# Attention turns of a fused token and text stage: the next turn's first two scores and maxima issued inside the text's down product

### What is the reference?

```python
# tokens, for each batch element (alpha and gamma mix the two attentions)
qkv_ecg_intra = _attn(proj(ecg, w1), proj(ecg, w2), proj(ecg, w3), scale)
qkv_ecg_inter = _attn(proj(ecg, w4), proj(pcg, w5), proj(pcg, w6), scale)
ecg_out = qkv_ecg_inter + alpha * qkv_ecg_intra
...
# text, for each of 4 layers
h = layer_norm(x, ln1_g[l], ln1_b[l])
...
x = x + ctx @ Wo[l] + bo[l]
h2 = layer_norm(x, ln2_g[l], ln2_b[l])
x = x + jax.nn.gelu(h2 @ W1[l] + b1[l], approximate=False) @ W2[l] + b2[l]
...
h = concatenate([tokens, text], axis=1)
h = h + linear_attention(layernorm(h))
h = h + experts(attention(layernorm(h)))
```

### What does the change do?

On TensorE the scores of units 0 and 1 of the next turn go between the first two and the last two texts of the down product, and the value projection of the next turn follows the down product at the end of the turn. Inside a turn the scores of unit n+1 are issued in step n, ahead of the turn of unit n-1, so that scores run one unit sooner; the turn of the text's first normalisation moves behind the values of its step. On VectorE the maxima of units 0 and 1 of the next turn come ahead of the text's residual, and the maximum of unit 2 comes ahead of the normalisation in step 1. On ScalarE the first exponential of the next turn comes ahead of the two copies of the projected values, at the end of the turn. For the first turn all this is done ahead of the loop, and there the value projection and the two scores no longer wait for the text's setup.

```diff
--- before.py
+++ after.py
@@ -659,14 +659,14 @@
                 for k, bank in enumerate((BANK_Q, BANK_K)):
                     pe.matmul(ps[:, bank, :], w_qk[:, k, :, :].rearrange("p a r -> p (a r)"), xT[:, :], start=True, stop=True).then_inc(S["proj_full"], 1)
 
-            def tok_project_v(b):
-                pe.wait_ge(S["out_done"], nth(b, UNITS, 1))
-                for half in range(2):
-                    for t in range(2):
-                        tile_ = 2 * half + t
-                        mm = pe.matmul(ps[:, BANK_V + half, t * 256:(t + 1) * 256], xT[:, tile_ * P:(tile_ + 1) * P],
-                                       w_tv[:, :], start=True, stop=True)
-                    mm.then_inc(S["proj_full"], 1)
+            def tok_project_v(b, half):
+                if half == 1:
+                    pe.wait_ge(S["out_done"], nth(b, UNITS, 1))
+                for t in range(2):
+                    tile_ = 2 * half + t
+                    mm = pe.matmul(ps[:, BANK_V + half, t * 256:(t + 1) * 256], xT[:, tile_ * P:(tile_ + 1) * P],
+                                   w_tv[:, :], start=True, stop=True)
+                mm.then_inc(S["proj_full"], 1)
 
             def tok_scores(b, n):
                 i, a = divmod(n, 4)
@@ -682,7 +682,6 @@
                 pe.wait_ge(S["prob_ready"], nth(b, UNITS, n + 1))
                 if n == 0:
                     pe.wait_ge(S["va_ready"], nth(b, 1, 1))
-                    pe.wait_ge(S["vb_ready"], nth(b, 1, 1))
                 else:
                     pe.wait_ge(S["probT_ready"], nth(b, UNITS, n))
                 for j in range(TT):
@@ -692,6 +691,8 @@
             def tok_values(b, n):
 
                 a = n % 4
+                if n == 0:
+                    pe.wait_ge(S["vb_ready"], nth(b, 1, 1))
                 pe.wait_ge(S["probT_ready"], nth(b, UNITS, n + 1))
                 pe.wait_ge(S["out_done"], nth(b, UNITS, n + 1))
                 for j in range(TT):
@@ -773,23 +774,18 @@
                 for j in range(KT):
                     pe.matmul(ps[:, BANKS_UP[j], 0:SEQ4], w_1[:, j * P:(j + 1) * P], hT[:, :], start=True, stop=True).then_inc(S["tx_f1"], 1)
 
-            def txt_down(l):
+            def txt_down(l, texts):
                 pe.wait_ge(S["tx_g"], nth(l, KT, KT))
                 pe.wait_ge(S["w2_loaded"], nth(l, 16, 16))
-                for b in range(BATCH):
+                for b in texts:
                     for j in range(KT):
                         mm = pe.matmul(ps[0:TXT, BANK_TY, b * D:(b + 1) * D], gact[:, j, b * TXT:(b + 1) * TXT],
                                        w_2[:, j, :], start=(j == 0), stop=(j == KT - 1))
-                mm.then_inc(S["tx_f2"], 1)
+                return mm
 
             def first_loop_turn(t, last=False):
 
-                tok_project_v(t)
                 for n in range(UNITS + 2):
-                    if n < UNITS:
-                        tok_scores(t, n)
-                    if n == AT_TURN1:
-                        txt_turn_norm(t, 1)
                     if n == AT_PROJECT:
                         txt_project(t)
                     if n in AT_VALUES:
@@ -811,6 +807,8 @@
                         mm.then_inc(S["l_wT"], 1)
                     if n == AT_TURN2:
                         txt_turn_norm(t, 2)
+                    if 1 <= n < UNITS - 1:
+                        tok_scores(t, n + 1)
                     if 1 <= n <= UNITS:
                         tok_turn(t, n - 1)
                     if n == UNITS + 1 and not last:
@@ -826,12 +824,21 @@
                         transpose(ps[:, BANK_XT, 2 * P:2 * P + NVEC[1]], vrow_f[:, :], NVEC[1]).then_inc(S["l_wT"], 1)
                     if n >= 2:
                         tok_values(t, n - 2)
+                    if n == AT_TURN1:
+                        txt_turn_norm(t, 1)
                     if n in AT_TURN:
                         txt_turn_probs(t, AT_TURN.index(n), 1)
                     if n == AT_UP:
                         txt_up(t)
                     if n == AT_DOWN:
-                        txt_down(t)
+                        txt_down(t, range(0, 2))
+                        if not last:
+                            for k in range(2):
+                                tok_scores(t + 1, k)
+                        txt_down(t, range(2, BATCH)).then_inc(S["tx_f2"], 1)
+                        if not last:
+                            for k in range(2):
+                                tok_project_v(t + 1, k)
 
             pe.wait_ge(S["const_pool"], 2)
             tok_turn_x(0)
@@ -841,6 +848,10 @@
             pe.wait_ge(S["const_pool"], 3)
             pe.wait_ge(S["params"], 16 * N_PARAMS)
             transpose(ps[:, 7, 0:NVEC[0]], vrow[:, :], NVEC[0]).then_inc(S["setup_psum"], 1)
+            for k in range(2):
+                tok_project_v(0, k)
+            for k in range(2):
+                tok_scores(0, k)
             pe.wait_ge(S["setup_done"], 1)
             with pe.Fori(0, BATCH - 1) as t:
                 first_loop_turn(t)
@@ -1276,9 +1287,10 @@
 
             def first_loop_turn(t, last=False):
                 for n in range(UNITS + 2):
-                    if n < UNITS:
+                    if 3 <= n < UNITS:
                         tok_max(t, n)
                     if n == AT_NORM1:
+                        tok_max(t, 2)
                         normalise(t, 1)
                     dve.drain()
                     if 1 <= n <= UNITS:
@@ -1320,6 +1332,9 @@
                     dve.bn_aggr(mv5[:, i, :], st5[:, 0, i, :])
                 dve.drain()
                 dve.tensor_copy(mv_l[:, bass.ds(t * TILES, TT), :], mv5[:, 0:TT, :]).then_inc(S["stat_tok"], 1)
+                if not last:
+                    for k in range(2):
+                        tok_max(t + 1, k)
                 txt_residual(t, "tx_f2", 2)
                 norm_stats(t, 3)
 
@@ -1348,6 +1363,8 @@
             dve.tensor_tensor(tx[:, :, :], tx[:, :, :], pos[:, :].unsqueeze(1).broadcast_to([TXT, BATCH, D]), ALU.add)
             dve.drain().then_inc(S["setup_done"], 1)
             norm_stats(0, 1)
+            for k in range(2):
+                tok_max(0, k)
             with dve.Fori(0, BATCH - 1) as t:
                 first_loop_turn(t)
             first_loop_turn(BATCH - 1, last=True)
@@ -1707,13 +1724,13 @@
                     act.wait_ge(S["proj_full"], nth(b, 5, k + 2))
                     act.activation(high[:, :], ps[:, bank, :], ACT.Copy).then_inc(S["qk_high"], 1)
 
+            def tok_copy_v(b, half):
+                act.wait_ge(S["proj_full"], nth(b, 5, 4 + half))
+                act.activation(v_tok[:, 2 * half:2 * half + 2, :], ps[:, BANK_V + half, :], ACT.Copy).then_inc(S["vb_ready" if half else "va_ready"], 1)
+
             def first_loop_turn(t, last=False):
-                act.wait_ge(S["proj_full"], nth(t, 5, 4))
-                act.activation(v_tok[:, 0:2, :], ps[:, BANK_V, :], ACT.Copy).then_inc(S["va_ready"], 1)
-                act.wait_ge(S["proj_full"], nth(t, 5, 5))
-                act.activation(v_tok[:, 2:4, :], ps[:, BANK_V + 1, :], ACT.Copy).then_inc(S["vb_ready"], 1)
                 for n in range(UNITS + 2):
-                    if n < UNITS:
+                    if 1 <= n < UNITS:
                         tok_exp(t, n)
                     if n == AT_PROJECT:
                         act.wait_ge(S["tx_q"], nth(t, 1, 1))
@@ -1738,6 +1755,9 @@
                         txt_gelu(t)
                     if n == UNITS + 1 and not last:
                         tok_high(t + 1)
+                        tok_exp(t + 1, 0)
+                        for k in range(2):
+                            tok_copy_v(t + 1, k)
                     if n == UNITS + 1 and last:
                         act.wait_ge(S["l_wT"], 2)
                         act.activation(w_lT[:, 4 * P:6 * P], ps[:, BANK_Q, 0:2 * P], ACT.Copy)
@@ -1748,6 +1768,9 @@
 
             tok_xT(0)
             tok_high(0)
+            for k in range(2):
+                tok_copy_v(0, k)
+            tok_exp(0, 0)
             act.wait_ge(S["setup_done"], 1)
             with act.Fori(0, BATCH - 1) as t:
                 first_loop_turn(t)
```

### Where does the old version spend its time?

One profiled execution on the slowest core, in us unless ns is written; L12 is line 12 of the kernel. 1 busy time (PEld: TensorE's weight loads), 2 busy tenths in 40 slices (PEclk: granted clock), 3 DMA queues, 4 the chain that ended last, 5 costly groups with the idle time before them and its releaser, 6 DMA issues.

```text
span 745.7 us, 13482 instructions
## 1 busy us (share of the span) xinstructions
PE 678.1 (91%) x4407; PEld 525.3 (70%) x4407; DVE 490.8 (66%) x1176; ACT 404.5 (54%) x837; POOL 125.9 (17%) x199
## 2 busy tenths in 40 slices
PE   2899899989989979899898888888999999999996
PEld 1677778768777755675576555545788888888896
DVE  3576566586667746556654674675478788778886
ACT  1465645655646545114211465366477878778775
POOL 5102300320220121322222730530100000000000
PEclk9999989999999998899999899899799999999999
DMA  2200200020052000000000000000061211121110
GB/s 76 85 2 4 71 11 4 14 67 0 4 154 67 2 1 0 2 2 1 0 2 10 1 1 2 0 0 0 5 155 44 72 43 56 56 56 34 31 32 8
DMA packets 25590, 21.89 MB, mean 29 GB/s; under 512 B 3766, under 2 KB 19516, under 8 KB 25551
## 3 DMA queue, kind: packets, MB, share of 16 engines
q1 hardware_dynamic: 25423, 21.23, 10.0%
q0 software_dynamic: 128, 0.16, 0.1%
HBM read 19.94 MB, written 1.28 MB: 28 GB/s over the span
## 4 chain that ended last, share of the span: by engine, by line
PE 75%; DVE 10%; issue 6%; DVEq 3%; ACT 3%; SPq 1%; POOL 1%; POOLq 0%; DMA 0%; ACTq 0%
PE ps L1130 14%; PE ps L1139 13%; PE ps L649 7%; PE ps L698 5%; PE ps L902 3%; PE ps L752 3%; PE ps L919 3%; PE ps L1031 3%; PE ps L897 2%; PE ps L1062 2%; PE ps L941 2%; PE ps L729 2%; PE ps L885 2%; PE ps L1076 2%; PE ps L781 1%
## 5 line engine op out<-in xcount | busy, mean ns | idle before, releaser
L1868 ACT ACTIVATE hid<-ps,vcol_f 128x512 f32<-128x512 f32 (+1 forms) x160 | 107.2, 675 | 43.1 <-PE ps L1130 43.1
L1626 DVE TENSOR_TENSOR hid_l<-hid,hid_h 128x512 fp32r<-128x512 f32 (+1 forms) x160 | 103.2, 648 | 35.7 <-ACT hid_h L1870 32.4
L1870 ACT ACTIVATE hid_h<-ps,vcol_f 128x512 fp32r<-128x512 f32 (+1 forms) x120 | 80.6, 672 | 0.0
L1678 ACT ACTIVATE prob<-ps,nmax 128x512 f32<-128x512 f32 x64 | 44.0, 687 | 53.8 <-DVE nmax L1190 51.6
L698 PE MATMUL ps<-v_tok,probT 128*128 128x128 f32 x512 | 71.8, 286 | 0.7 <-DVE seq L1205 0.4
L698 PEld LDWEIGHTS ps<-v_tok,probT 128*128 128x128 f32 x512 | 66.3, 202 | 3.0 <-issue 2.9
L1130 PE MATMUL ps<-y_h,w_h 128*128 (+2 forms) x160 | 61.2, 383 | 0.0
L1130 PE MATMUL ps<-y_l,w_h 128*128 (+2 forms) x160 | 61.2, 382 | 0.0
L1130 PE MATMUL ps<-y_h,w_l 128*128 (+2 forms) x160 | 61.1, 382 | 0.0
L1139 PE MATMUL ps<-hid_h,w_l 128*128 128x512 f32 (+1 forms) x160 | 59.7, 373 | 0.0
L1139 PE MATMUL ps<-hid_l,w_h 128*128 128x512 f32 (+1 forms) x160 | 59.5, 372 | 0.0
(11 more groups left out here) (281 smaller groups left out, 1413.0 us busy)
## 6 DMA issues: line engine op xcount, KB each, us to landing
gate_b<-gimg_d SPq DMA_DIRECT2D x32, 256.0 KB, 3.2
w<-in_L_txt_W SPq DMA_DIRECT2D x8, 256.0 KB, 2.8
w_raw<-in_L_ffn_W SPq DMA_DIRECT2D x8, 256.0 KB, 3.8
w_e<-in_L_ffn_W SPq DMA_DIRECT2D x8, 256.0 KB, 4.7
gate_b<-gtxt_d SPq DMA_DIRECT2D x8, 154.0 KB, 2.9
x_in<-in_x SPq DMA_DIRECT2D x4, 256.0 KB, 3.9
out<-seq SPq DMA_DIRECT2D x4, 256.0 KB
w_k<-in_L_txt_Wk SPq DMA_DIRECT2D x4, 64.0 KB, 2.0
```

The lines of the kernel that those rows point to most:

```text
L1626: dve.tensor_tensor(hid_l[:, e % 2, f, 0:width], hid[:, n % 4, 0:width], hid_h[:, e % 2, f, 0:width].bitcast(F32), ALU.subtract).then_inc( ...
L1678: act.activation(prob[:, n % 2, :], ps[:, n % 2, :], ACT.Exp, bias=nmax[:, n:n + 1], accum_out=psum_e[:, n:n + 1]).then_inc(S["prob_ready" ...
L1868: op = act.activation(hid[:, n % 4, 0:width], ps[:, n % 4, 0:width], ACT.Gelu_apprx_tanh, bias=bias)
L1870: op = act.activation(hid_h[:, e % 2, f, 0:width], ps[:, n % 4, 0:width], ACT.Gelu_apprx_tanh, bias=bias)
```

### How fast was the old version?

| | |
|---|---|
| time, median of 3 (lowest to highest) | 747.14 us (745.32 to 747.43) |
| profiled execution: time / span | 747.42 / 745.7 us |
| granted TensorE clock, mean | 0.958 |
| TensorE matmul busy | 678.1 us, 91% |
| VectorE busy | 490.8 us, 66% |
| ScalarE busy | 404.5 us, 54% |
| GpSimd busy | 125.9 us, 17% |
| chain that ended last | PE 75%, DVE 10%, issue 6%, ACT 3% |
| TensorE busy, 22.7 to 77.0 us (first turn) | 50.98 of 54.30 us |
| TensorE busy, 91.0 to 136.0 us (second turn) | 43.51 of 45.00 us |

### What was predicted before the run?

The prediction took TensorE to bound the first stage, with idleness and low clock at turn boundaries. Gains of 3.5 + 2 + 2.5 = 8 us gave 739 us, range 731 to 746, with chance 0.83 of faster.

### Faster or slower?

Change in run time: +2.3%.

The changed kernel takes 763.25 us (median of 4, 759.87 to 764.27) against 746.66 us for the kernel before (median of 4): 1.0226 times as long, with a 95% interval of 1.0206 to 1.0247. The prediction was 739 us, faster. Ratios here leave out runs that lie more than 1.5% above the fastest of their kernel, which further down concerns two runs of one kernel. All of the loss lies in the changed stage. The last turn's down product starts at 267.36 us in the trace of the kernel before and at 284.17 us in that of the changed one, 16.8 us later, and the two spans (745.7 and 762.5 us) differ by the same 16.8 us.

The account below looks back on a forecast made before the run.

Parts of the forecast that it names:

- scores one unit sooner let the exponential run earlier: Inside a turn: copy of the turned probabilities stops holding TensorE, 3.5 us in all, of which 2.5 us was counted.
- The forecast's way to the slower side: Text normalisation's turn before projection: TensorE waits, clock falls behind every boundary, 4 us each, giving 751 us; slower had chance 0.06.
- Pauses at the turn boundary: Turn boundaries: splitting pauses gains nothing itself, but saves about half of 6.8 us of low clock, 3.5 us.
- First turn: Value projection idles 2.83 us until the text's setup is done; starting without it is worth 2 us.
- The sum: Whole change: 3.5 us boundary clock, 2 us first turn, 2.5 us sooner scores, together 8 us faster.

### Why was the prediction wrong?

**The main cause.** The forecast was 8 us faster; the change made the kernel slower by 16.6 us because it took away the work that stood between the turn of the text's probabilities and the text's values. In the kernel before, the token scores (0.49 us) ran there, while ScalarE copied the turned probabilities (0.42 us). With the scores moved behind the text's work of the step, TensorE waits 0.5 to 0.6 us for that copy 16 times, 8.4 us, and behind these pauses the granted clock falls from 2.4 to 1.2 GHz in the middle of every turn, which costs another 20.5 us by the clock's record (an estimate, somewhat high: with the 8.4 us it makes 28.9 us, and 26.3 us came back when both were taken away). With the scores put back ahead of the text's values in those four steps of a turn, and all else as changed, the kernel took 736.95 us instead of 763.25 us, the wait came to 0.5 us, and the clock stayed up. With the text's values alone moved ahead of the scores in the old kernel, the same 8.4 us of waits appeared and the kernel took 783.17 us against 745.66 us.

**The step that failed** was the one on the order inside a turn: "scores one unit sooner let the exponential run earlier", worth 2.5 us. It looked at what the scores produce and not at what their place covered. The rows to read were there in the kernel before, one among its waits and one in its timeline:

```profile
PEld ps L752 <- ACT tpT L1692: 5.2, 13, 0.4
```
```profile
44.37 1.27 PE L752 MATMUL ps<-tv,tpT 77*77 77x17 f32 x16 [0.17 <-ACT tpT L1692]
```

The weight load of the text's values waited for ScalarE's copy 13 times even with the scores in between, and the first values of a turn waited 0.17 us: the cover was used up to the last tenth of a microsecond, so nearly all of the time that the scores had filled had to come back as idle time. At the first values of a turn the wait went from 0.17 to 0.59 us. The forecast's way to the slower side was also at another place, the turn of the text's normalisation ahead of its projection. That wait came (0.95, 0.95 and 0.69 us at the three boundaries) and did not bring the clock down. The 751 us that the forecast named for this case is more than its own terms give: three losses of 4 us in place of the 3.3 us of clock loss that it had left in would add 8.7 us to the forecast of 739 us, which is 748 us.

**The rest, point by point.**

- *Pauses at the turn boundary: no gain in themselves, the gain is the clock's (3.5 us of a possible 6.8).* The mechanism held and the size was too small. The pauses of 1.76, 1.71 and 2.35 us gave way to two shorter ones at each boundary, 0.35 and 0.95 us (0.34 and 0.69 at the third), and the clock stayed at full speed behind all three. Read from the kernel before in stretches of 4 us, the low clock there had cost 8.6 us, and all of it came back. With only the boundary and the start changed the kernel took 735.43 us, 0.9873 of the kernel before, and the clock stayed up there too. What the new start adds was not measured by itself.
- *First turn: 2 us from starting the value projection without waiting for the text's setup.* The 2.83 us wait went, but its worth is not shown. With the scores back over the copy, the first down product starts at 79.28 us against 81.47 us, 2.2 us sooner, which is the number that was forecast. But two executions with the old start differ by more than that. One of the first turn's text products that comes before any text's values, in the kernel before and then in the one in which only those values were moved:

```profile
40.36 0.74 PE L729 MATMUL ps<-kbd,tqT 128*77 128x308 f32 x2 [0.28 <-DVE ts L1255]
```
```profile
37.12 0.74 PE L729 MATMUL ps<-kbd,tqT 128*77 128x308 f32 x2 [0.32 <-DVE ts L1255]
```

  The two are 3.2 us apart with the same instructions ahead of them. In the second kernel, the text's key products already ran at full speed (0.79 us from 29.65 us on, against 1.40 us from 30.94 us on), so differences of the clock at the start can hide a term of 2 us.
- *Sooner scores: 2.5 us less waiting for the copy of the token's turned probabilities.* That wait fell from 3.5 to 1.3 us, but a wait of the scores for the exponential that frees their bank, 2.9 us, took its place. With and without the sooner scores (copy covered) the kernel took 736.95 and 735.43 us, and a turn at full clock 59.92 and 59.22 us from one down product to the next: no gain shows, and a loss of 0.7 us a turn does.
- *The sum.* Of its three terms (3.5 + 2 + 2.5 = 8 us) only the clock's at the boundaries is shown, at 8.6 us instead of 3.5; it is most of the 9 to 10 us that the kernels with the new boundary and a covered copy gained. The changed kernel's account is then, as an estimate from the traces: +20.5 us of clock in mid-turn, -8.6 us of clock at the boundaries, +6.2 us of TensorE's waits in all (17.2 against 11.0 us behind the first 32 us), and -2.3 us at the start (the product shown above starts at 38.07 instead of 40.36 us), which makes 15.8 us of the 16.8 between the two profiled executions.

**On the clock.** In this case TensorE ran at one of two levels (1.00 and 0.50 in the rows). The Trainium skill, "TensorE: Matmul & The Clock Gate", in the section "What's actually happening", says that a monitor sets the gate by how busy the engine has recently been; the traces agree in so far as the clock is at full speed in mid-turn where the copy is covered and at 0.50 where it is not. But it also stayed at 0.50 for 11 us in which TensorE was busy without a pause by the profile. In the section "A second HAM failure mode: psum-queue depth-cycling" the same page tells of another kernel in which frequent short idle times between groups of matmuls make the clock swing between its levels. The trace agrees in kind: with four pauses of 0.5 to 0.6 us in a turn, the clock went down and came back once in each turn here.

### What carries over to other kernels?

Before an instruction is moved on the engine that sets the pace, look at both sides of its old place: which neighbour ran there while another engine worked, and how much slack the next instruction had (an idle time of a tenth or two, or a weight load that already waits, says none). Count what each such pause does to TensorE's clock as well as its own length: here, taking away 7.9 of 8.4 us of pauses gave back 26.3 us. When a change bundles two moves, price them apart: one gained 10 us, the other lost more than that.

### What did the runs show of the hardware that was not expected?

- Short pauses can bring the clock down where a longer one does not. Four of 0.5 to 0.6 us, 4 to 6 us apart, brought it down in every turn; waits of up to 1.04 us at the boundaries left it up in each of the four kernels with the new boundary. A pause of 1.75 us at a boundary left it up once, and five others of 1.71 to 2.35 us were each followed by a low stretch. With the text's values alone moved in the old kernel, the clock fell right behind the first pause of 0.59 us in three turns of four. With two short pauses in a turn it fell in two turns of four, in one and the same execution. Ten runs of that kernel lay between 741.49 and 754.90 us, where four of the kernel with all places covered lay between 733.57 and 737.79 us. In these runs neither the length of a pause nor the number of pauses alone told what the clock would do.
- Once down, the clock stayed down for 7 to 14 us in the turns of the changed kernel, although TensorE was busy the whole time behind the last pause.
- At the start of the kernel before, the record gives a granted clock of 1.00 while matmuls take the lower level's time: the values at 28.37 us took 1.91 us there and 1.06 us from 35.38 us on, and in the changed kernel, where the record says 0.50, those at 24.70 us took 1.92 us. The durations decide where the two disagree, so the mean clock of the page (0.958) is too high for that kernel by this stretch.
